# Edge walk of a graph attention layer: a loop body of 36 turns, twelve rounds, instead of 144 turns, three rounds

### What is the reference?

```python
q = (x @ Wq + bq).reshape(n, HEADS, D)        # 8 heads of 32
k = (x @ Wk + bk).reshape(n, HEADS, D)
v = (x @ Wv + bv).reshape(n, HEADS, D)
logits = jnp.einsum('ehd,ehd->eh', q[dst], k[src]) / jnp.sqrt(jnp.float32(D))
seg_max = jax.ops.segment_max(logits, dst, num_segments=n)
expv = jnp.exp(logits - seg_max[dst])
denom = jax.ops.segment_sum(expv, dst, num_segments=n)
attn = expv / denom[dst]
agg = jax.ops.segment_sum(attn[:, :, None] * v[src], dst, num_segments=n)
```

### What was edited?

One constant is smaller: a round of the loop holds 36 turns instead of 144, so `PASSES` is 12 instead of 3. The remainder is 5 turns in both.

```diff
 STEPS = NG + NW - 1
 LOOP = 6
 RUN = 1 + LOOP * (-(-(STEPS - 1) // LOOP))
-PASS = 24 * LOOP
+PASS = 6 * LOOP
 OHR = 9
```

### What does the profiler show before the change?

One profiled execution on the slowest core, in us unless ns is written; L12 is line 12 of the kernel. 1 busy time (PEld: TensorE's weight loads), 2 busy tenths in 40 slices (PEclk: granted clock), 3 DMA queues, 4 the chain that ended last, 5 costly groups with the idle time before them and its releaser, 6 DMA issues. The chain is left out here.

```text
span 4068.7 us, 106076 instructions
## 1 busy us (share of the span) xinstructions
PE 3333.3 (82%) x26108; PEld 2451.3 (60%) x26109; DVE 3424.8 (84%) x9273; ACT 2519.5 (62%) x6305; POOL 2603.8 (64%) x2723
## 2 busy tenths in 40 slices
PE   7887999999999999999999973488888778887610
PEld 2334777777777777777777762355555555555410
DVE  8897999999999999999999989666666666666467
ACT  4445777777777777777777765455555545555310
POOL 3225777777677777677777732277777777777740
PEclk9998999999999999999999995599999999999755
DMA  6536888888888888888888856211111111111147
GB/s 217 193 129 212 256 254 251 253 253 252 238 251 249 259 251 254 242 243 252 253 254 252 251 186 203 59 23 32 32 33 32 28 32 32 32 29 30 27 123 266
DMA packets 367690, 683.50 MB, mean 168 GB/s; under 512 B 70294, under 2 KB 240482, under 8 KB 367074
## 3 DMA queue, kind: packets, MB, share of 16 engines
q0 software_dynamic: 157888, 427.05, 38.4%
q1 hardware_dynamic: 183106, 223.68, 16.2%
q10 hardware_dynamic: 26080, 25.70, 2.1%
HBM read 588.41 MB, written 87.78 MB: 166 GB/s over the span
## 5 line engine op out<-in xcount | busy, mean ns | idle before, releaser
L746 POOL DMA_INDIRECT KV<-kv_d,src_i x1564 | 1483.5, 949 | 568.3 <-issue 450.7
L1389 POOL DMA_INDIRECT re_src<-src_tab_d,rsrc x1024 | 987.7, 965 | 312.1 <-issue 245.3
L1013 PE MATMUL agg_ps<-msg,oh 128*128 128x264 f32 x3512 | 891.2, 397 | 1.6 <-DVE agg_ps L834 1.6
L1013 PEld LDWEIGHTS agg_ps<-msg,oh 128*128 128x128 f32 x3512 | 632.6, 190 | 87.7 <-ACT oh L923 1.7
L966 PE MATMUL Q<-q,ohT 128*128 128x256 bf16 x5328 | 660.3, 274 | 1.6
L909 ACT ACTIVATE square<-iota_b,off 128x128 bf16<-128x128 bf16 x1784 | 569.3, 392 | 0.3
L851 DVE TENSOR_REDUCE lg<-prod 128x32 f32<-128x1024 f32 x443 | 540.4, 1220 | 15.2
L839 DVE TENSOR_TENSOR msg<-KV,weigh_ps 128x1056 f32<-128x1056 f32 x439 | 543.0, 1237 | 6.0 <-issue 6.0
L847 DVE TENSOR_TENSOR prod<-KV,Q 128x1024 f32<-128x1024 f32 x443 | 533.0, 1203 | 16.7 <-PE Q L966 8.8
L966 PEld LDWEIGHTS Q<-q,ohT 128*128 128x128 bf16 x5328 | 492.6, 98 | 61.4 <-issue 0.5
L1597 PE MATMUL ex_y_ps<-ex_w,ex_hid 128*112 128x256 f32 x1792 | 440.3, 389 | 0.0
(11 more groups left out here) (264 smaller groups left out, 5711.8 us busy)
## 6 DMA issues: line engine op xcount, KB each, us to landing
q<-q_d SPq DMA_DIRECT2D x446, 192.0 KB
y_d<-ex_y ACTq DMA_DIRECT2D x56, 448.0 KB
rg_ye<-y_d SPq DMA_DIRECT2D x7, 3584.0 KB, 11.8
KV<-kv_d,src_i POOLq DMA_INDIRECT x1564
nu_xs<-xs_d SPq DMA_DIRECT2D x7, 2688.0 KB, 11.9
re_src<-src_tab_d,rsrc POOLq DMA_INDIRECT x1024
kv_d<-pr_kv SPq DMA_DIRECT2D x49, 260.0 KB, 2.2
xs_d<-pr_xs SPq DMA_DIRECT2D x49, 256.0 KB, 2.4
```

The source lines that it names most:

```text
L746: pool.indirect_dma_start(out=KV[:, t % (KVR * G), :], out_offset=None, in_=k.kv_d, in_offset=bass.IndirectOffsetOnAxis(ap=k.src_i[:, t:t ...
L1013: m = pe.matmul(agg_ps[:, 0:HEADS * HW], oh32[ring(s, 2)][:, t, :], msg[ring(s, 2)][:, t, :, :].rearrange("p h e -> p (h e)"), start=False ...
L1389: pool.indirect_dma_start(out=gs[:, t % (RING * RG), :], out_offset=None, in_=k.src_tab_d, in_offset=bass.IndirectOffsetOnAxis(ap=k.rsrc[: ...
```

### What were the times without the change?

| | us |
|---|---|
| measured, median of 3 | 4073.66 |
| the profiled execution | 4070.53 |
| its span | 4068.7 |
| VectorE (DVE) busy | 3424.8 (84%) |
| TensorE (PE) busy | 3333.3 (82%) |
| GpSimd (POOL) busy | 2603.8 (64%) |
| ScalarE (ACT) busy | 2519.5 (62%) |

### What did the forecast say?

The prediction took VectorE to bound the loop, without slack. Nine added returns at 7.9 us each on 4073.7 us gave 4145 us, with a range of 4118 to 4162 us.

### Faster or slower?

Change in run time: +1.3%.

| | before | after |
|---|---|---|
| median, us | 4073.15 (6 runs) | 4127.79 (6 runs) |
| the profiled execution, us | 4070.53 | 4123.07 |
| its span, us | 4068.7 | 4121.3 |
| first to last product of queries and keys (the walk), us | 2069.4 | 2134.4 |
| from the last product to the end of the span, us | 1651.0 | 1638.1 |

The change makes the kernel 54.6 us slower: ratio 1.0134, 95% interval 1.0121 to 1.0147. In the two profiled executions the walk is 65.0 us longer, and what lies behind it is 12.9 us shorter.

A forecast was written before the change was run, and what follows sets the result against it.

The forecast's parts named there:

- What bounds the walk: In the changed loop, VectorE was said to be the bound, with few waits and no slack to take a pause back.
- The price of a return: At each return to the loop's top, about 7.9 us lost, 3.2 us of it issue ahead of the first operation.
- The stages behind the walk: Stages after the loop were said to start when it ends; no change of their length was put in the sum.
- What the slow turns behind a return are: Four turns after a return: engines refill at a lower TensorE clock; register reloads included; the 7.9 us beyond 3.2 us issue.
- The clock: Behind a return, the granted TensorE clock averages 0.66 over ten microseconds, between 1.2 and 2.4 GHz; within the 7.9 us.
- The way to no loss: Loop returns cost about 1 us because the shorter body stays at hand, giving 4069 us; held unlikely, within 0.2% 0.05.
- The way out of the loop: Leaving the last round was said to add nothing, since it stays one exit.

### Why was the prediction right, and which term was mis-sized?

The change made the kernel 54.6 us slower (4127.79 against 4073.15 us), because each return to the top of the loop stops the instruction stream of the engine that takes it. At the eleven returns VectorE's queue stands still for 3.8 us on the mean (4.1 us at the third: branch at 893.3, next instruction at 897.4 us). 2.7 us of that are idle time of the engine, and 3.6 us more are lost to register loads in the three turns behind it. With VectorE's loop alone cut to 36 turns the kernel already took 4125.38 us, and with no return at all it took 4048.49 us.

- **What bounds the walk.** The prediction held that VectorE bounds it, without slack to take a pause back. That was right. All of VectorE's pauses reach the end of the walk: nine added returns made it 65.0 us longer. With no return, VectorE waited for only 1.1 us between 600 and 2380 us.
- **The price of a return.** The prediction took 7.9 us, from one return of the kernel before. The nine added ones cost 7.2 us each (65.0 / 9). The reading was sound, but it rested on one return of a spread. Read in the same way, over five turns, the eleven returns of the changed kernel cost 6.6 to 8.1 us, 7.4 us on the mean, and the two of before 7.9 and 8.4 us. The two of before also had longer pauses of VectorE, 6.9 us for the two against 27.3 us for ten after the change. The lower price took about 6 us off the sum.
- **The stages behind the walk.** The prediction had them start later and last as long, and this step failed: they became 12.9 us shorter (1651.0 to 1638.1 us). This is the largest part of the difference between the 72 us forecast and the 54.6 us measured. The expert stage's 1024 gathers on GpSimd run one behind the other through the whole stage, and one took 952 ns on the mean instead of 965 ns, which is 13.3 us in sum. In the other kernels the two move together: at 964 ns the rest took 1650.9 us, at 957 ns 1643.6 us. No instruction of that stage was changed, and no row that the prediction used pointed to it. How near the forecast came to the measured time is chance as far as this term goes. What makes a gather longer is told below as far as the traces show it.
- **What the slow turns behind a return are.** The prediction put them down to engines that refill and to the lower TensorE clock, with the register loads as a part. The loads are the larger part on VectorE: its idle time behind the pause stands ahead of the three operations that read a register not loaded yet. Making the engines forget their registers nine times more, without a jump, cost 2.4 us each time, of which 1.6 us show as waits; behind a jump the same loads show 3.6 us of waits, the queue having no lead over its engine. That the lost lead makes this difference is argued from the rows and wasn't isolated; that run also moved two of the loads ahead of their waits.
- **The clock.** It isn't without effect, but it doesn't add up with the rest. With TensorE's loop alone cut to 36 turns, its pause and the lower clock behind it (twelve query matmuls in 2.72 instead of 1.47 us) cost 5.3 us a return, nearly all in one turn. In the changed kernel this falls into the same time as VectorE's own loss, and all returns together cost 7.2 us, not 12.3 us.
- **The way to no loss.** A shorter body that stays at hand for the engines would have made returns cheap. The prediction held this unlikely, and for the bounding engine it didn't happen: with 18 turns in the body a return cost 7.9 us, and VectorE's queue stood still for 3.8 us with 36 and with 18 turns (1038 and 534 instructions between two branches). The effect itself is real, though. With 18 turns SyncE's body had 277 instructions, and its queue stood still for 0.3 us instead of about 3.3 us at 547 instructions.
- **The way out of the loop** was said to cost nothing. That was right: the branch that isn't taken lasted 55 ns on VectorE's queue and 93 ns on TensorE's.

### What carries over to other kernels?

A hardware loop with a long body pays for each return, not for its length: here 7 to 9 us each time in a stage in which VectorE has no slack, so that one round of 432 turns was 0.5% faster than three rounds (some 7 us of this lay in the stages behind the walk) and 24 rounds 3.8% slower. Price a return from the start times of one operation of the bounding engine, over all turns until they are regular again and over several returns, and look at the registers that the body loads ahead: they are lost at the return. An engine's return that lies off the bounding engine's path isn't free either, when another engine waits for its results within a turn: 5.3 us for TensorE, 1.7 us for ScalarE. A body short enough to stay at hand has a cheap jump, as SyncE's with 277 instructions had, but it still forgets its registers: at the 2.4 us that a reload cost without a jump, bodies of 6 turns with 71 returns would lose an estimated 170 us.

### What did the runs show of the hardware that wasn't expected?

- **A return is a fetch of instructions, in each engine by itself.** In the five microseconds from 893 to 898 us, around a return, the DMA queues of the kernel after show one packet of instructions on queue q8 and three on q14, beside 318 packets on the queue of the gathers. Over the whole span, q14 and q8 had 370 and 246 such packets in the kernel before. With VectorE's loop alone at 36 turns they had 388 and 245, with ScalarE's alone 393 and 247, with TensorE's alone 370 and 257. So nine added returns of VectorE bring 18 packets on q14, and those of TensorE bring 11 on q8. Forgetting the registers without a jump left them at 371 and 249, no return at all at 332 and 238, and all loops at 36 turns gave 428 and 258. With 18 turns they were 396 and 266: fewer on q14 than with 36 turns in spite of the twelve further returns, in the kernel in which SyncE's start stays at hand. That the 4.1 us are the way of these blocks through the busy DMA engines wasn't tried. The branch by itself is short: 63 ns on VectorE's queue. The Trainium skill has a compare-and-branch at about 108 ns (page "Advanced Engine Details and Errata", section "Control Flow Timing"); the measured number decides, and what a loop pays is the gap behind it.
- **A register load takes 0.3 us, and what belongs to it more.** The view of the loading line in the kernel after, 893 to 915 us:

```profile
L730 DVEq FUSED_REGOPS  x22: 46/190/190, 897.6 to 914.9; - x22
...
L730 DVEq TENSOR_LOAD <-g_tab x9: 301/305/315, 897.7 to 914.6; - x9
```

  The median load is 305 ns, with up to 190 ns of register operations ahead of it; one that isn't fully covered shows as 0.3 to 0.8 us of idle time. The Trainium skill gives about 200 ns for a register (page "Runtime: NRT & Kernel Launch", section "Instruction fetch mechanics"); here it is half as much again.
- **An untouched stage changed its length.** The page's rows of the expert stage's gathers, before and after the change:

```profile
L1389 POOL DMA_INDIRECT re_src<-src_tab_d,rsrc x1024 | 987.7, 965 | 312.1 <-issue 245.3
```

```profile
L1389 POOL DMA_INDIRECT re_src<-src_tab_d,rsrc x1024 | 974.4, 952 | 311.9 <-issue 247.3
```

  Counted in the two traces, 74 of the 1024 gathers took over 1 us before and 28 after. Of the 74, 70 overlapped VectorE's subtraction of L1448 (25 of the 28 after), which overlaps about 175 gathers in either kernel. So the stage seems to be longer or shorter by how the steps of the two engines happen to fall against each other; with 36 turns that fell well. It isn't the whole of it: with the registers forgotten only 38 of 56 long gathers overlapped that subtraction, and with one round 55 of 71, at a mean of 959 ns. This is a coincidence in time seen in traces, and no run isolated it.
